# The queries' sum with the maxima moved from TensorE's bank to a GpSimd addition, and GpSimd's order of work rewritten

**Trace summary.** One profiled execution on the slowest core, in us unless ns is written; L12 is line 12 of the kernel. 1 busy time (PEld: TensorE's weight loads), 2 busy tenths in 40 slices (PEclk: granted clock), 3 DMA queues, 4 the chain that ended last, 5 costly groups with the idle time before them and its releaser, 6 DMA issues.

```text
span 957.4 us, 17438 instructions
## 1 busy us (share of the span) xinstructions
PE 859.8 (90%) x5250; PEld 591.8 (62%) x5250; DVE 663.0 (69%) x1741; ACT 614.9 (64%) x1330; POOL 488.2 (51%) x657
## 2 busy tenths in 40 slices
PE   3768778699999899999999999999999998999980
PEld 2345545699989455555555555555555554999980
DVE  3788887556353878788697887978878882445361
ACT  4777556667664277766777667676776777666640
POOL 1457867643256433434565545446154323557773
PEclk9887778799999699999999999999999998999995
DMA  8986102133349334253442543415434202223374
GB/s 296 401 328 253 34 23 66 42 97 112 103 111 290 101 107 147 69 174 122 147 130 67 179 142 103 162 56 160 138 115 151 67 3 70 66 82 97 98 225 120
DMA packets 88139, 125.76 MB, mean 131 GB/s; under 512 B 10800, under 2 KB 59440, under 8 KB 83632
## 3 DMA queue, kind: packets, MB, share of 16 engines
q1 hardware_dynamic: 69264, 64.20, 21.4%
q0 software_dynamic: 17920, 59.86, 19.4%
q10 hardware_dynamic: 864, 0.60, 0.2%
HBM read 71.59 MB, written 57.21 MB: 135 GB/s over the span
## 4 chain that ended last, share of the span: by engine, by line
PE 68%; DVE 15%; POOL 4%; issue 4%; DMA 4%; ACT 3%; SPq 1%; ACTq 0%; POOLq 0%; DVEq 0%
PE banks L1752 13%; PE banks L1784 12%; PE banks L1693 11%; PE banks L1772 11%; PE banks L1707 5%; PE banks L1499 3%; DVE mpad_odd L842 3%; PE banks L1505 3%; POOL yt L1323 2%; DMA res<-in_x 2%; PE banks L1844 2%; DVE attn L670 2%; DVE tsum L660 2%; POOL ybuf L1340 2%; PE banks L1761 1%
## 5 line engine op out<-in xcount | busy, mean ns | idle before, releaser
L1146 ACT ACTIVATE wstage<-banks 128x512 f32<-128x512 f32 x512 | 275.4, 599 | 111.8 <-PE banks L1772 109.7
L1752 PE MATMUL banks<-room 128*128 128x512 f32 x512 | 231.2, 458 | 4.6 <-DVE mpad_even L842 2.7
L1772 PE MATMUL banks<-qpm,room 128*128 128x512 f32 x512 | 202.6, 399 | 0.6 <-ACT wstage L1146 0.6
L842 DVE TENSOR_REDUCE mpad_even<-banks 128x1 fp32r<-128x512 f32 x256 | 163.5, 683 | 42.3 <-PE banks L1752 40.7
L842 DVE TENSOR_REDUCE mpad_odd<-banks 128x1 fp32r<-128x512 f32 x256 | 163.0, 682 | 26.6 <-PE banks L1752 25.0
L1752 PEld LDWEIGHTS banks<-room 128*128 128x128 f32 x512 | 98.6, 193 | 106.1 <-DVE mpad_odd L842 46.2
L1693 PE MATMUL banks<-xtok,wpair 128*128 128x128 f32 x1280 | 158.7, 278 | 0.0
L1693 PEld LDWEIGHTS banks<-xtok,wpair 128*128 128x128 f32 x1280 | 152.3, 195 | 0.5 <-issue 0.5
L792 DVE TENSOR_TENSOR acts<-banks,gel 128x512 f32<-128x512 f32 x80 | 55.2, 690 | 122.3 <-ACT gel L1095 122.2
L1784 PE MATMUL banks<-wstage 128*32 128x512 f32 x1024 | 137.2, 608 | 0.0
L1772 PEld LDWEIGHTS banks<-qpm,room 128*128 128x128 f32 x512 | 96.9, 190 | 20.6 <-ACT wstage L1146 7.1
(11 more groups left out here) (186 smaller groups left out, 1254.9 us busy)
## 6 DMA issues: line engine op xcount, KB each, us to landing
room<-kd POOLq DMA_DIRECT2D x32, 1024.0 KB, 5.2
xs<-yrow SPq DMA_DIRECT2D x8, 2048.0 KB, 14.4
room<-qd POOLq DMA_DIRECT2D x32, 256.0 KB, 4.6
xin<-xs SPq DMA_DIRECT2D x80, 65.0 KB
xin<-xs SPq DMA_DIRECT2D x80, 64.0 KB
ys<-yrow SPq DMA_DIRECT2D x20, 256.0 KB, 2.6
qd<-qh SPq DMA_DIRECT2D x16, 256.0 KB, 2.9
kd<-kh SPq DMA_DIRECT2D x16, 256.0 KB, 3.1
```

The lines of the kernel that those rows point to most:

```text
L842: dve.tensor_reduce(mpad[group % 2][:, at % T, hh, ONE:ONE + 1], scored[:, :], AX.X, ALU.max, negate=True).then_inc(m["sc_max"], 1)
L1146: act_e.activation(eb[:, n % EBUFS, h * S:(h + 1) * S], bank[KEY_BANKS[key % 3]][:, :], ACT.Exp, scale=SCALE_B).then_inc(m["st_exp"], 1)
L1752: pe.matmul(bank[SCORE_BANKS[n % 3]][:, :], qp[:, g, t * P:(t + 1) * P], kp[:, hh, g, :], start=True, stop=True).then_inc(m["sc_ps"], 1)
L1772: pe.matmul(bank[KEY_BANKS[n % 3]][:, :], kp[:, hh, g, t * P:(t + 1) * P], qpm[:, g % 2, :], start=True, stop=True).then_inc(m["st_ps"], 1)
```

**Timings so far.**

| what | value |
|---|---|
| time, median of 3 runs | 960.64 us (959.82 to 964.79) |
| the profiled execution's own time | 959.44 us |
| its span in the profile | 957.4 us |
| TensorE (PE) busy | 859.8 us, 90% of the span |
| VectorE (DVE) busy | 663.0 us, 69% |
| ScalarE (ACT) busy | 614.9 us, 64% |
| GpSimd (POOL) busy | 488.2 us, 51% |
| chain that ended last, PE's share | 68% |

**Task.**

```python
    x = x + _L0_attn_a_ref(_layernorm(x), ...)
    x = x + _L0_ffn_ref(_layernorm(x), ...)        # top 2 of 8 experts
    x = x + _L0_attn_b_ref(_layernorm(x), ...)
    x = x + _L0_ffn_ref(_layernorm(x), ...)

def _L0_attn_b_ref(x, head_mask, qkv_w, qkv_b, fc_w, fc_b):
    ...                                            # N, S = 8, 512; H, hd = 16, 8
    energy = jnp.einsum('nhqd,nhkd->nhqk', q, k)
    attention = jax.nn.softmax(energy / jnp.sqrt(jnp.float32(hd)), axis=-1)
    out = jnp.einsum('nhqk,nhkd->nhqd', attention, v)
    out = out.transpose(0, 2, 1, 3).reshape(N, S, H * hd)
    return jnp.einsum('nsd,ed->nse', out, fc_w) + fc_b
```

**Patch.** The queries' identity product leaves `max_rows`, and bank 7 holds the transposed maxima alone. ScalarE copies them to a new tile `maxt`. GpSimd adds `qp` and `maxt` into `qpm` in a new function, `shifted_queries`. Gathers can be issued in parts, and GpSimd's order in `heads_batch` is written anew, with one `shifted_queries` for each group.

```diff
         qpm = sb("qpm", [P, 2, S], F32R)
+        maxt = sb("maxt", [P, 2, S])
...
             def maxima_in(b, g):
                 act_e.wait_ge(m["qpm_ps"], b * G + g + 1)
-                copy(qpm[:, g % 2, :], bank[7][:, :]).then_inc(m["qpm_ready"], 1)
+                if b * G + g >= 2:
+                    act_e.wait_ge(m["qpm_ready"], b * G + g - 1)
+                copy(maxt[:, g % 2, :], bank[7][:, :]).then_inc(m["maxt_ready"], 1)
...
-            def gathered(f, b):
+            def gathered(f, b, begin=0, end=2 * T):
...
                 for t in range(T):
                     for c in range(2):
+                        if not begin <= t * 2 + c < end:
+                            continue
...
+            def shifted_queries(b, g):
+
+                pool.wait_ge(m["maxt_ready"], b * G + g + 1)
+                if b * G + g >= 2:
+                    pool.wait_ge(m["st_ps"], (b * G + g - 1) * T * GH)
+                pool.tensor_tensor(qpm[:, g % 2, :], qp[:, g, :], maxt[:, g % 2, :], ALU.add).then_inc(m["qpm_ready"], 1)
+
             def queries_in(b, g):
 
                 if b:
-                    pool.wait_ge(m["qpm_ps"], (b - 1) * G + g + 1)
+                    pool.wait_ge(m["qpm_ready"], (b - 1) * G + g + 1)
...
                 if i >= 2:
                     scatter_tagged(i - 2, 0)
+                shifted_queries(i, 1)
                 if prepare:
                     split(i + 1)
-                    for g in range(G - 1):
+                    for g in range(2):
                         queries_in(i + 1, g)
                         if g == 0:
                             keys_in(i + 1, 0)
+                if finish:
+                    finish_normalised(i - 1)
+                shifted_queries(i, 2)
                 if i >= 2:
                     scatter_tagged(i - 2, 1)
-                if finish:
-                    finish_normalised(i - 1)
+                if i < 4:
+                    gathered(0, i + 4, 0, T)
                 if prepare:
+                    queries_in(i + 1, 2)
                     keys_in(i + 1, 1)
                     values_placed(i + 1, 0)
                     values_placed(i + 1, 1)
+                shifted_queries(i, 3)
+                if prepare:
                     queries_in(i + 1, 3)
                     keys_in(i + 1, 2)
                     values_placed(i + 1, 2)
-                if i < 4:
-                    gathered(0, i + 4)
+                    if i < 4:
+                        gathered(0, i + 4, T, 2 * T)
+                    shifted_queries(i + 1, 0)
...
             gathered(0, 2)
+            shifted_queries(0, 0)
             gathered(0, 3)
...
                 pe.wait_ge(m["sc_max"], (b * G + g + 1) * T * GH)
-                pe.matmul(bank[7][:, :], identr[:, :], qp[:, g, :], start=True, stop=False)
                 for t in range(T):
                     last = pe.matmul(bank[7][:, t * P:(t + 1) * P], mpad[g % 2][:, t, :, :].rearrange("p h c -> p (h c)"), identr[:, :],
-                                     start=False, stop=t == T - 1)
+                                     start=True, stop=True)
                 last.then_inc(m["qpm_ps"], 1)
-                side_used("qpm_ready", b * G + g + 1)
+                side_used("maxt_ready", b * G + g + 1)
```

More of the change, by code:

```diff
@@ L241, in build @@
             bnormed bxt_ps bxt_ready bqkv_ps qv_ready qh_ready ql_ready va_ready
-            sc_ps sc_max qpm_ps qpm_ready st_ps st_exp pv_done ov_ready on_ps on_ready ont_ps
+            sc_ps sc_max qpm_ps maxt_ready qpm_ready st_ps st_exp pv_done ov_ready on_ps on_ready ont_ps
             ont_ready fc_ps res_b stored zeroed ones_ready""".split()
```

**After the run.** The kernel now needs 5.8% more time.

The kernel after takes 1018.06 us in the median of 4 runs (1011.77 to 1018.77), the kernel before 960.23 us. The ratio is 1.058, with a 95% interval of 1.055 to 1.062: slower by about 58 us. The profiled execution took 1011.77 us with a span of 1009.8 us, so the traces have 52.4 us of the difference between them.

A forecast was written before the change was run, and what follows sets the result against it. The prediction took TensorE to set the pace in the heads stage. From 960.6 us, minus 7 (product), plus 37 (step 8) and 5 (step 4), it got 995.6, less an estimated 6 returned: 990 us, range 966 to 1008.

The forecast's parts named there:

- Taking the identity product out gains 0.23 us in each of 32 groups, 7 us.: Heads stage, TensorE: removing the queries' identity product, once per group, gains 32 x 0.23 = 7 us.
- At step 8 GpSimd can't normalise before VectorE's statistics are there, needs 5.5 us, then adds: a stall of 5.3 us in seven batches, 37 us.: Heads, step 8: addition ends at 604.8, TensorE arrives at 599.54; it stalls 5.3 us in seven batches, 37 us.
- VectorE and ScalarE catch up in the stall, which returns 6 us: Heads, during TensorE's stalls: VectorE and ScalarE catch up, returning an estimated 6 us of the summed loss.
- for TensorE's pace behind the stall the sum has nothing: Heads, behind the step 8 stalls: no term for slower TensorE work; granted clock read as 1.00.
- Step 4 costs 1 us in five batches.: Heads, step 4: GpSimd adds after the scatters until about 584.9, TensorE arrives at 584.02; 1 us in five batches, 5 us.
- Steps 12 and 16 are in time.: Heads, steps 12 and 16 of each batch: GpSimd's addition looks to be in time, so no loss was counted.
- The strongest way to the other side: Heads: GpSimd finds statistics earlier or stalls are fully given back; only 7 us count, 953 us; chance of faster 0.09.

**Why the prediction was wrong in size.**

The prediction was slower, 990 us within 966 to 1008; measured were 1018.06 us. The direction and the place were right, the size was not. **The main cause of the loss** is the place of one addition in GpSimd's fixed order: the one for step 8 stands behind the normalisation for the router. TensorE sits idle for it in seven of the eight batches, 5.3 us each (6.1 in the last), and then works for 3.0 to 6.3 us at half its clock. With the normalisation moved behind the addition, and nothing else changed, the kernel took 973.9 us, 44 us less.

Point by point:

- *Taking the identity product out gains 0.23 us in each of 32 groups, 7 us.* Right. Doubling the product in the kernel before cost 7.7 us, and in the kernel after the intervals from one group to the next at step 12, where no addition is late, are 0.21 to 0.33 us shorter.
- *At step 8 GpSimd can't normalise before VectorE's statistics are there, needs 5.5 us, then adds: a stall of 5.3 us in seven batches, 37 us.* Right. TensorE's matmuls sat idle 5.2 to 5.3 us six times and 6.1 us once, 37.6 us in all, and the interval, with the clock kept up, grew by about 5 us.
- *VectorE and ScalarE catch up in the stall, which returns 6 us; and for TensorE's pace behind the stall the sum has nothing.* **This is the step that failed**, in both of its halves. The larger is the term put at nothing, without a reason: the clock behind the stall. The granted clock fell from 1.00 to 0.50 at each of the seven stalls, and TensorE then did 35 us of its work at 0.50. With the idle time mostly filled by useless products, nearly the same wait, and the clock at 1.00, the kernel took 1000.8 us, 17 us less. The smaller is the return of 6 us, for which no row was given: with the clock kept up, the seven intervals grew by 35.2 us, 36.8 with the product's gain added back, against 37.6 us of stalls. So about 1 us came back at most. The prediction read the granted clock of 1.00 off the page of the kernel before, whose digits say only 0.9 or more; its trace does give 1.00 there from 360 to 770 us, but that is the clock of a TensorE that hardly waits.
- *Step 4 costs 1 us in five batches.* About right: the interval grew by 0.6 to 0.7 us in these five, 0.9 with the product's gain added back.
- *Steps 12 and 16 are in time.* Right for the kernel after, but for one place that the prediction didn't look at: the first batch's addition for step 0 stands ahead of eight gathers, which then delay the next batch's normalisation. TensorE waited 3.6 us for it, and with the gathers moved ahead of that addition the loss was gone.

With the return of 6 us left out, 17 us for the clock and 3.6 us for the first batch the forecast of 990 us becomes 1017, against 1018.06 measured.

A page of the Trainium skill would have warned of the failed step: "TensorE: Matmul & The Clock Gate", section "HAM oscillation — how this bites in real kernels", describes a kernel whose TensorE comes back cold after each wait, and counts the extra time as the slow stretch times (1 - 1.2/2.4), its half. The trace agrees: the 35 us at 0.50 behind the seven stalls give by that factor an estimate of 17.5 us, and filling the stalls gave back 17 us. The same page (section "Wait — 56ns, not 53.3ns?") gives 426.7 ns cold and 215.7 ns warm from one 512-column matmul to the next; here it is 0.43 us at 0.50 and 0.23 us, a little more than the page's figure, at 1.00.

The strongest way to the other side was that the stalls don't count and only the 7 us do. No kernel's median came near its 953 us. With the additions for steps 4, 8 and 12 ahead of what delayed them, and the gathers behind them, the kernel took 960.65 us, as much as the kernel before within its interval (0.999 to 1.003). The 7 us gained are paid back: in four batches eight gathers then stand ahead of the addition for step 0, and that interval is 0.7 to 1.1 us longer than before; in the same batches step 8 stays 0.3 to 1.4 us longer, in part perhaps by waits for VectorE's maxima, whose cause stays open.

**What to carry to other kernels.**

When a small operation on the path of the busiest engine moves to an engine with a fixed order of work, what counts is not its 1.3 us but what stands ahead of it there, and when that can start: here a normalisation that waited for a third engine. Price such a stall as its length plus half the stretch that TensorE then runs at the lower clock: here 5.3 us plus 1.5 to 3.2 us. And a block of work moved behind one addition stands ahead of the next: the gathers that left step 12 came back as a loss at step 0. A gain of 7 us, spread as 0.23 us over 32 places, leaves no room for one late addition per batch.

**What the runs showed of the hardware.**

- Seven stalls of TensorE, six of 5.3 us and one of 6.1 us, were followed by 3.0 to 6.3 us of work at a granted clock of 0.50: stalls of one length don't cost the same each time. With the stall cut to 3.1 us (4.0 in the last batch), six of seven were still followed by 0.50, for 3.1 to 3.4 us of work, and one was not. Behind 0.6 us of idle time at step 4 of the fifth batch the granted clock stayed at 1.00.
- Useless work can pay: 204 products of constants, run while TensorE would have waited, made the kernel 17 us faster, since the clock stayed at 1.00.
- GpSimd's addition of 128x512 took 1.28 us in all 32 places, and VectorE's reductions took as long as before (682 and 684 ns, against 682 and 683): no slowing of one by the other shows.
